# Layer-norm scaling moved to ScalarE, a tail variance that carries its constant, and a later start of VectorE's loop

## What was changed

Three things are changed. The eight scalings of a pass leave VectorE: ScalarE computes `xn = rs * x + shift` with an identity activation, where GpSimd makes `shift = -(mean * rs)` in two more small operations behind its power. In the tail ScalarE squares with a scale of 1/sqrt(32), each group of 32 squares has a 33rd column that holds the constant 1e-8, and VectorE's one sum over 33 gives the variance with its constant, so that `tve` falls away. The slots in the tables are as before. VectorE's program also begins with 34 increments of a semaphore that nothing waits for.

```diff
+FETCH_PAD = 34
 VECTOR_AT = {
-    "stats": (0, 0), "xn": (0, 3), ...
-    "stats2": (1, 5), "xn2": (1, 11), ...
+    "stats": (0, 0), ...
+    "stats2": (1, 5), ...
 SCALAR_AT = {
-    "adj": (0, 4), "lex": (2, 14), "sq": (0, 11), "sq2": (2, 4), "fex": (3, 11),
+    "xn": (0, 3), "xn2": (1, 11), "adj": (0, 4), "lex": (2, 14), "sq": (0, 11), "sq2": (2, 4), "fex": (3, 11),
...
+        self.sqe = squares.rearrange("p (g d) -> p g d", d=D + 1)
+        self.sq = self.sqe[:, :, 0:D]
...
+            pool.memset(squares[:].rearrange("p a (g d) -> p (a g) d", d=D + 1)[:, :, D:D + 1], EPS_FFN)
...
+            def norm_scale(b, two):
+                power(g_pool, rs[:], ve[:])
+                pool.wait_ge(g_pool.sem, g_pool.after(b, "rs" + two))
+                pool.tensor_tensor(shift[:], mv[:, :, 0], rs[:], ALU.mult).then_inc(g_pool.sem, 1)
+                pool.wait_ge(g_pool.sem, g_pool.after(b, "scaled" + two))
+                pool.tensor_tensor(shift[:], shift[:], minus[:], ALU.mult).then_inc(g_pool.sem, 1)
...
+                def normalise(b, src, two):          # ScalarE
+                    act.wait_ge(g_pool.sem, g_pool.after(b, "shift" + two))
+                    for c in range(C):
+                        i = nc.scalar.activation(xn[:, c, :], src[:, c, :], ACT.Identity, bias=shift[:, c:c + 1],
+                                                 scale=rs[:, c:c + 1])
+                    i.then_inc(g_act.sem, 1)
...
-                                nc.scalar.activation(t.sq, t.xc, ACT.Square).then_inc(t.act.sem, 1)
+                                nc.scalar.activation(t.sq, t.xc, ACT.Square, scale=float(D) ** -0.5).then_inc(t.act.sem, 1)
...
             nc.vector.memset(KT[96:98], -MSCALE).then_inc(k_rows, 1)
+            for _ in range(FETCH_PAD):
+                held(dve)                            # sem_inc of "waits_passed"
...
-                def normalise(b, src, two):          # VectorE
-                    dve.wait_ge(g_pool.sem, g_pool.after(b, "rs" + two))
-                    for c in range(C):
-                        i = nc.vector.tensor_scalar(xn[:, c, :], src[:, c, :], mv[:, c, 0:1], rs[:, c:c + 1],
-                                                    ALU.subtract, ALU.mult)
-                    i.then_inc(g_dve.sem, 1)
...
-                        step("vs" + two, nc.vector.tensor_reduce(t.vs, t.sq, AX.X, ALU.add))
-                        step("ve" + two, nc.vector.tensor_scalar(t.ve, t.vs, 1.0 / D, EPS_FFN, ALU.mult, ALU.add))
+                        step("vs" + two, nc.vector.tensor_reduce(t.vs, t.sqe, AX.X, ALU.add))
```

More of the change, by code:

```diff
@@ L74 @@
 ]
+PLACE_AT = (0, 3)
 V_SLOT, OM_SLOT = 7, 0
 VECTOR_AT = {
[2 rows of a table removed]
[2 rows of a table added]
     "var": (0, 10), "xs": (1, 1), "nzf": (1, 14), "y2": (2, 2), "mean2": (2, 3), "xc2": (2, 3), "var2": (2, 4),
@@ L193, with __init__ @@
 class Tail:
-    def __init__(self, first, sem, tile):
+    def __init__(self, first, sem, tile, squares):
         self.first = first
+        self.sqe = squares.rearrange("p (g d) -> p g d", d=D + 1)
+        self.sq = self.sqe[:, :, 0:D]
         def groups(name):
@@ L203, in small @@
             return tile(f"{name}_{first}", NH * C)
-        self.y, self.xc, self.sq, self.xs = groups("ty"), groups("txc"), groups("tsq"), groups("txs")
+        self.y, self.xc, self.xs = groups("ty"), groups("txc"), groups("txs")
         self.fx, self.fo, self.mul = groups("fx"), groups("fo"), groups("fmul")
         self.g, self.w, self.u = self.y, self.sq, self.xs
-        self.sum, self.mean, self.vs, self.ve, self.rs = small("tsum"), small("tmean"), small("tvs"), small("tve"), small("trs")
+        self.sum, self.mean, self.vs, self.rs = small("tsum"), small("tmean"), small("tvs"), small("trs")
         self.fxT, self.nzf, self.h1r, self.h1m, self.out = [
@@ L213, in __init__ @@
         self.fmax, self.fsum, self.frec = [tile(f"{name}_{first}", C) for name in ("fmax", "fsum", "frec")]
-        self.dve = Steps(sem(f"tail_vector_{first}"), ("y", "sum", "mean", "xc", "vs", "ve", "xs", "nzf", "u", "w", "y2", "sum2",
-                                                       "mean2", "xc2", "vs2", "ve2", "xs2", "fmax", "fsub", "fsum", "frec", "fgs",
+        self.dve = Steps(sem(f"tail_vector_{first}"), ("y", "sum", "mean", "xc", "vs", "xs", "nzf", "u", "w", "y2", "sum2",
+                                                       "mean2", "xc2", "vs2", "xs2", "fmax", "fsub", "fsum", "frec", "fgs",
                                                        "out"), first)
@@ L301, in build @@
         rs = sb("rs", [P, C])
+        shift = sb("shift", [P, C])
+        minus = sb("minus", [P, C])
         xn = sb("xn", [P, C, H])
@@ L351, in build @@
         mixed = sb("mixed", [P, C, NH, D])
-        tail_a = Tail(0, sem, lambda name, width: sb(name, [P, width])[:])
+        squares = sb("squares", [P, 2, NH * C * (D + 1)])
+        tail_a = Tail(0, sem, lambda name, width: sb(name, [P, width])[:], squares[:, 0])
         spare = PT[:].rearrange("p a w -> p (a w)")
@@ L360, in from_spare @@
             return spare[:, taken[0] - width:taken[0]]
-        tail_b = Tail(B - 1, sem, from_spare)
+        tail_b = Tail(B - 1, sem, from_spare, squares[:, 1])
         MX = ctx.enter_context(nc.psum_tensor("MX", [P, MX_BANKS, 512], F32))
@@ L403, in build @@
         khi_done = sem("k_high")
[L404 to L407, removed]
+        g_dve = Steps(sem("prep_vector"), ("stats", "aggr", "var", "deg0", "rec0", "gs0", "agg0", "deg1", "rec1",
+                                           "gs1", "agg1", "x2", "stats2", "aggr2", "var2", "nz"))
+        g_act = Steps(sem("prep_scalar"), ("xn", "adj", "h0", "h1", "xn2"))
+        g_pool = Steps(sem("prep_pool"), ("rs", "scaled", "shift", "rs2", "scaled2", "shift2"))
         x_dve = Steps(sem("mix_vector"), ("zr", "lg", "lgb", "lmax", "lsub", "lsum", "lrec", "lw", "lw2"))
@@ L588, in _ @@
             pool.memset(mhalf[:], -0.5)
+            pool.memset(minus[:], -1.0)
             for t in (ident, identb, maskneg):
@@ L627, in body @@
                             pool.wait_ge(g_dve.sem, g_dve.after(v + 1, "var"))
-                            power(g_pool, rs[:], ve[:])
+                            norm_scale(v + 1, "")
                         if ph.prep and at == POOL_AT["rs2"]:
                             pool.wait_ge(g_dve.sem, g_dve.after(v + 1, "var2"))
-                            power(g_pool, rs[:], ve[:])
+                            norm_scale(v + 1, "2")
                         for n in range(NH):
@@ L639, in tail @@
                 if at == POOL_AT["trs"]:
-                    pool.wait_ge(t.dve.sem, t.dve.after(b, "ve"))
-                    power(t.pool, t.rs, t.ve)
+                    pool.wait_ge(t.dve.sem, t.dve.after(b, "vs"))
+                    power(t.pool, t.rs, t.vs)
                 if at == POOL_AT["trs2"]:
-                    pool.wait_ge(t.dve.sem, t.dve.after(b, "ve2"))
-                    power(t.pool, t.rs, t.ve)
+                    pool.wait_ge(t.dve.sem, t.dve.after(b, "vs2"))
+                    power(t.pool, t.rs, t.vs)
                 for step in ("g", "fx", "h1m", "g2", "fo", "fmul"):
@@ L769, in shared_use @@
                     elif name == "xnT":
-                        pe.wait_ge(g_dve.sem, g_dve.after(v + 1, "xn"))
+                        pe.wait_ge(g_act.sem, g_act.after(v + 1, "xn"))
                         dst, full = shared(name, k)
@@ L792, in shared_use @@
                     elif name == "xn2T":
-                        pe.wait_ge(g_dve.sem, g_dve.after(v + 1, "xn2"))
+                        pe.wait_ge(g_act.sem, g_act.after(v + 1, "xn2"))
                         dst, full = shared(name, k)
@@ L963, in body @@
                         at = (k, s)
+                        if ph.prep and at == SCALAR_AT["xn"]:
+                            normalise(v + 1, xin, "")
+                        if ph.prep and at == SCALAR_AT["xn2"]:
+                            normalise(v + 1, x2, "2")
                         if ph.prep and at == SCALAR_AT["adj"]:
@@ L1069, in prep @@
                         layernorm_stats(b, xin, "")
-                    if at == VECTOR_AT["xn"]:
-                        normalise(b, xin, "")
                     for i in range(2):
@@ L1092, in prep @@
                         layernorm_stats(b, x2, "2")
-                    if at == VECTOR_AT["xn2"]:
-                        normalise(b, x2, "2")
                     if at == VECTOR_AT["nz"]:
@@ L1268, in body @@
                             prep(v + 1, at)
-                        if ph is PHASES[0] and at == VECTOR_AT["xn"]:
+                        if ph is PHASES[0] and at == PLACE_AT:
                             place()
```

## The program it belongs to

```python
def _layernorm(x, axis=-1, eps=1e-05):
    m = jnp.mean(x, axis=axis, keepdims=True)
    v = jnp.var(x, axis=axis, keepdims=True)
    return (x - m) / jnp.sqrt(v + eps)
...
    x = x + _L0_gnn_ref(_layernorm(x, axis=-1), adj, ...)      # graph step: messages over adj, relu
    x = x + _L0_ffn_ref(_layernorm(x, axis=-1), ...)           # 4 heads x 4 experts of causal attention, gates,
                                                               # then layernorm(mixed + resid), fc1, relu, fc2,
                                                               # layernorm(hx + fx) (eps 1e-8), gated output
```

## Baseline

| what | value |
|---|---|
| median of 3 runs | 1255.41 us (1254.78 to 1258.33) |
| profiled execution | 1255.02 us, span 1253.1 us |
| TensorE (PE) busy | 1115.6 us, 89% |
| VectorE (DVE) busy | 970.0 us, 77% |
| ScalarE (ACT) busy | 636.3 us, 51% |
| GpSimd (POOL) busy | 594.5 us, 47% |
| chain that ended last | PE 63%, DVE 20%, issue 8%, ACT 2% |
| 400 to 600 us | PE 189.1, DVE 165.2, ACT 111.3, POOL 107.2 us busy of 200; granted clock 1.00 |
| instruction queue q8 | 29 packets, 0.48 MB |

### One profiled run, no edit

One profiled execution on the slowest core, in us unless ns is written; L12 is line 12 of the kernel. 1 busy time (PEld: TensorE's weight loads), 2 busy tenths in 40 slices (PEclk: granted clock), 3 DMA queues, 4 the chain that ended last, 5 costly groups with the idle time before them and its releaser, 6 DMA issues.

```text
span 1253.1 us, 30462 instructions
## 1 busy us (share of the span) xinstructions
PE 1115.6 (89%) x9492; PEld 644.7 (51%) x9584; DVE 970.0 (77%) x2173; ACT 636.3 (51%) x1330; POOL 594.5 (47%) x475
## 2 busy tenths in 40 slices
PE   4789899999999999999999999999999999998823
PEld 2446464555656455555655455565545555554412
DVE  3577767787878888887888878787888888777476
ACT  1245554645555555545555564555556555554411
POOL 2012352636464564547455463646456454747321
PEclk8789999999999999999999999999999999999956
DMA  3342333333413333241423323241333322130000
GB/s 108 96 125 73 107 81 95 83 104 80 119 49 97 93 82 95 79 115 46 131 66 87 102 67 107 77 120 50 96 93 83 95 80 74 53 101 7 19 17 17
DMA packets 81894, 102.37 MB, mean 82 GB/s; under 512 B 11700, under 2 KB 61364, under 8 KB 81844
## 3 DMA queue, kind: packets, MB, share of 16 engines
q1 hardware_dynamic: 81844, 101.72, 29.1%
HBM read 63.41 MB, written 23.07 MB: 69 GB/s over the span
## 4 chain that ended last, share of the span: by engine, by line
PE 63%; DVE 20%; issue 8%; ACT 2%; DVEq 1%; POOL 1%; POOLq 0%; ACTq 0%
PE O L708 10%; PE MX L678 9%; PE ST L693 8%; PE SH L744 6%; PE SH L715 4%; PE SH L789 4%; PE MX L682 3%; PE SH L761 3%; PE SH L756 3%; PE SH L736 3%; DVE mx L1027 2%; PE ST L696 2%; DVE xn L1045 2%; PE SH L778 2%; DVE zr L1145 2%
## 5 line engine op out<-in xcount | busy, mean ns | idle before, releaser
L1027 DVE TENSOR_REDUCE mx<-MX 128x1 f32<-128x384 f32 (+3 forms) x704 | 430.9, 637 | 113.5 <-PE MX L682 99.1
L886 ACT ACTIVATE PT<-ST 128x512 f32<-128x512 f32 (+1 forms) x704 | 361.3, 558 | 135.5 <-PE ST L696 131.9
L558 POOL TENSOR_TENSOR psum<-PT 128x768 f32<-128x768 f32 x128 | 229.8, 1816 | 178.6 <-ACT PT L886 172.3
L678 PE MATMUL MX<-KT,QT 96*128 96x512 f16 (+3 forms) x1024 | 255.8, 303 | 19.8 <-DVE mx L1027 15.9
L693 PE MATMUL ST<-QT,KT 98*128 98x512 f16 (+1 forms) x704 | 236.4, 364 | 4.3 <-ACT PT L886 2.0
L708 PE MATMUL O<-PT,V 128*32 128x512 f32 (+3 forms) x2048 | 181.8, 444 | 16.4 <-ACT PT L886 16.0
L678 PEld LDWEIGHTS MX<-KT,QT 96*128 96x128 f16 x1024 | 91.6, 98 | 158.8 <-issue 65.1
L682 PE MATMUL MX<-maskneg,identb 128*128 128x128 bf16 (+2 forms) x676 | 162.1, 240 | 0.0
L618 POOL TENSOR_TENSOR trs<-tve,mhalf 128x16 f32<-128x16 f32 x30 | 87.3, 2912 | 146.2 <-DVE tve L1183 144.9
L696 PE MATMUL ST<-masknegT,identb 128*128 128x128 bf16 (+1 forms) x640 | 147.8, 231 | 0.0
L618 POOL TENSOR_TENSOR rs<-ve,mhalf 128x4 f32<-128x4 f32 x32 | 32.6, 1018 | 195.3 <-DVE ve L1040 195.3
(11 more groups left out here) (179 smaller groups left out, 1701.0 us busy)
## 6 DMA issues: line engine op xcount, KB each, us to landing
QT<-q_scratch SPq DMA_DIRECT2D x128, 256.0 KB, 3.8
adj_i<-adj SPq DMA_DIRECT2D x16, 1024.0 KB, 6.4
q_scratch<-qhi SPq DMA_DIRECT2D x64, 128.0 KB
q_scratch<-qlo SPq DMA_DIRECT2D x64, 128.0 KB
mrep<-nonzero_scratch SPq DMA_DIRECT2D x64, 128.0 KB
xin<-x SPq DMA_DIRECT2D x16, 256.0 KB, 3.0
x2ring<-x SPq DMA_DIRECT2D x16, 256.0 KB, 2.5
KT<-khi SPq DMA_DIRECT2D x128, 32.0 KB, 3.1
```

The lines of the kernel that those rows point to most:

```text
L558: pool.tensor_tensor(psum[:, e0:e0 + ne], first, second, ALU.add).then_inc(added, 1)
L678: nc.tensor.matmul(MX[:, mx_bank(n, pos), i * w:i * w + w], QT[0:96, n, e0 + i, P * c:P * c + P], KT[0:96, n, 0:w], start=(i == 0), stop=F ...
L886: nc.scalar.activation(PT[:, n % 2, a:a + ne * w], ST[:, (11 * n + c) % 2, 0:ne * w], ACT.Exp, scale=SCALE).then_inc(exp_done, 1)
L1027: nc.vector.tensor_reduce(mx[:, n % 2, e0:e0 + ne, c], tile, AX.X, ALU.max).then_inc(mx_free, 1)
```

## Expected

The prediction took TensorE to bound the loop, with VectorE mattering where it runs late. 0.8 us per pass x 16 batches gave 13 us, start cost and tail savings about cancelling: 1255.4 - 13 = about 1242 us, range 1227 to 1258.

## Timing with the edit

Run time stayed within half a per cent, down by 0.37%.

The changed kernel takes 1251.33 us (median) against 1255.41: a ratio of 0.9963, 95% interval 0.9951 to 0.9975. One of its seven executions took 6067.03 us and is left out of the ratio, which is that of the other runs and not of the two medians (0.9967). The change is faster, by 4.1 us, a third of what was forecast. The profiled execution has a span of 1250.2 us (1253.1 before). VectorE is busy for 898.7 us in place of 970.0, ScalarE for 683.2 in place of 636.3, GpSimd for 607.1 in place of 594.5, TensorE for 1114.9 in place of 1115.6. So 71 us were taken off VectorE and 4 us came of it.

The account below looks back on a forecast made before the run.

Parts of the forecast that it names:

- a gain of 0.8 us per pass with the first scaling hidden: In each pass: about 1.0 us of TensorE's waits back, less some 0.2 us for moved stretch; 13 us over 16 batches.
- the case for the other side: First scaling delays exponentials and row-sum copies 1.4 us per pass, stretch lands on mx or mlo: 1265 us; slower, chance 0.20.
- The price of a scaling: Eight scalings per pass at 0.34 us each: 2.8 us off VectorE, and the same 2.8 us added to ScalarE.
- A supply of instructions that comes late and whose places move with the program's addresses: Cause read into VectorE's stretched instructions; the second scaling's 2.3 us of stretch per pass would be moved, not deleted.
- 1.0 us back per pass: TensorE's waits on VectorE for mx (0.6 us) and mlo (0.9 us): about 1.0 of 1.5 us recovered per pass.
- the 1.4 us set for it: At the start, first scaling and conversion run in series: 1.4 us once, about offset by short constants dropped from the tail.

## Looking back

### Why the prediction was half right

**Direction and range held, the size did not.** Forecast were 1242 us and a gain of 13 us; measured were 1251.33 us and 4.1 us.

**The main cause of the small gain: moving the first layer norm's scaling to ScalarE costs about as much as moving the second one wins.** With the first put back on VectorE alone the kernel took 1235.33 us, so on ScalarE, with the two operations of GpSimd that go with it, it costs 16.0 us; with the second put back alone it took 1269.03 us, so that move wins 17.7 us. The difference is 1.7 us. If the two moves add up, which no run shows, some 2 of the 4.1 us are left to the shorter tail and the increments. The increments alone made no difference (0.9995, 0.9982 to 1.0008); the tail was not measured by itself.

**The step that failed first: a gain of 0.8 us per pass with the first scaling hidden.** The prediction saw that the first scaling stands ahead of the conversion of adj on ScalarE, and put its cost into the case for the other side only, at 1.4 us per pass; in the sum it stood with nothing per pass. The trace after shows ScalarE 0.59 us idle until GpSimd has made the shift, then 1.65 us at the scaling; the conversion starts 2.25 us later in its pass, the row-sum copy 1.04 us later, and TensorE, which was bound by its own work in this stretch, waits for ScalarE. In the middle of the run a pass takes 71.30 us with both scalings moved and 70.31 us with the second alone, so the first costs 0.99 us; against the 71.67 us of the kernel before, the change wins 0.37 us per pass where 0.8 was forecast. By an estimate from these numbers, ScalarE, an engine that is busy for half of the time, had about 1.2 us of slack at this place (2.25 less 1.04). No run put the first scaling behind the conversion, so how much of its cost the order makes is not shown.

**The price of a scaling was taken from the wrong engine.** The sum used VectorE's 0.34 us on ScalarE too. There one takes 0.48 us, and four in a row 1.65 us against 1.11. The Trainium skill, "ScalarE: Activation LUTs", section "What ACT_TABLE_LOAD costs", gives 186 ns and 0.833 ns per element, and 93 ns for each operand read through a pointer; an estimate from these, for 128 elements with scale and bias by pointer, is 479 ns, and the trace agrees with a median of 479.

**"A supply of instructions that comes late and whose places move with the program's addresses" was wrong.** So the prediction read the VectorE instructions that take several times their usual time, and it let this stretch move on to other places. The second scaling waited for GpSimd, whose addition of probabilities (two operations of 1.8 us) begins 0.5 us ahead of it. With the 34 increments alone the longest scaling had 1852 ns (1849 before) and the output sum a median of 1255 (1256), so nothing moved; with GpSimd's addition made to wait for the second scaling the four took 1.04 us in place of 3.70, and the kernel took 1246.37 us. So the stretch of the second scaling was deleted by the move and not displaced. The second scaling won 17.7 us in all, 1.1 us per pass, where 0.8 us had been set for the whole relief; the wait alone, which deletes the stretch and leaves the scalings on VectorE, won 8.9 us by the medians. For the tail's operation that adds the constant, and for the output sum, the same cause is argued only: in the kernel before one such operation (1.19 us in place of 0.18) ends at 606.82 us and an addition of GpSimd at 606.79, but no run kept the two apart.

**Of TensorE's waits for VectorE, mx was read rightly and mlo wrongly.** The prediction expected 1.0 us back per pass of the 1.5 us that TensorE waits for two results of VectorE: mx, the row maxima (0.6), and mlo, what a 16-bit copy of them leaves over (0.9). The 0.6 us for mx went, and came back when the second scaling alone was put back on VectorE. The 0.9 us for mlo stayed to the tenth. In the chain that ended last in the kernel before it stands behind the output sum (663.18 us; mlo at 666.10), which was not touched and still takes 1.256 us. But VectorE's timeline puts 0.59 us between the two down to TensorE's next product, before and after, and no run took the stretch of the output sum away, so its share of the 0.9 us is open.

**The start costs more than the 1.4 us set for it.** In the changed kernel the second scaling of batch 0 starts 3.4 us later (27.5 in place of 24.1 us): 0.6 us is a later landing of the weights in this execution (9.3 us in place of 8.7), about 1.5 the scaling ahead of the conversion, 0.7 TensorE's products with adj (4.58 us in place of 3.90; why is not shown), and 0.6 GpSimd's two new operations. At the first statistics of batch 2 the lag is 4.9 us. With the first scaling back on VectorE it is 1.1 us there, so most of the cost of the start is part of the 16.0 us above.

### What to carry to other kernels

An instruction that takes several times its usual time at the same place of every pass, with no wait named, should first be laid beside what the other engines do at that moment. If it ends with an instruction of GpSimd, a wait that keeps the two apart is a cheap test: here one wait won 8.9 us, and moving the second scaling away won 17.7. Judge each half of a move by the place it lands in, not by the new engine's busy share: of two equal moves to a half-idle ScalarE, the one that fell mostly into 1.3 us of idle time of the kernel before and took a stretched instruction off VectorE won 17.7 us, and the one ahead of a long conversion lost 16.0. Where a change does the same thing in several places, undo each place alone before calling the whole small: with the first scaling left on VectorE the gain was 19.9 us in place of 4.1.

### What was not expected of the hardware

- Beside GpSimd's additions of 1.8 us, single VectorE operations of 0.34 us took up to 1.85 us; where GpSimd started later than VectorE's four scalings, these took 1.04 us together.
- VectorE's output sum, with both inputs in SBUF, has 0.69 us where GpSimd is idle and 1.26 us beside its products, and GpSimd's half-sum that follows took 1.05 us where its others take 0.73: both engines' operations are longer there. No run kept these apart.
- Reductions of 528 elements that run through the column of constants took 702 ns in place of 686 for 512, and saved a 0.17 us operation.
